# Audio tower on eight cores: Silu in place of tanh, masks as two factors of 64 rows, own tokens picked ahead of the queries, a new order

## The chip, the cores and the metric

The kernel runs on the 8 cores of one Trainium2 chip, four on each die. A core has TensorE (matrix products, with its own weight loads), VectorE, ScalarE, GpSimd and SyncE, which here issues most of the DMAs. A run's time is the device time of the slowest core in microseconds (us); the profile is of one execution, shown for its slowest core.

Two cores work on each of the four sequences. Both compute the first two blocks for the whole sequence, and each of them then takes the third block for three of the six tiles of 125 tokens (its "own" tokens). No core talks to another.

## What is computed

```python
def tok(x):                       # 4 sequences x 750 tokens x 192 features
    xe = x @ W_in.T               # 384 features
    xc = conv(xe, conv_w, padding 1, 4 taps) + conv_b
    h = silu(xc)
    y = (silu(h @ W_x.T) * silu(h @ W_z.T)) @ W_out.T
    return gamma * (y - mean) / (std + 1e-6) + beta
def attn(x):                      # 12 heads of 16, causal
    q, k, v = split(x @ w_attn.T + b_attn)
    return softmax(causal(q @ k.T / 4)) @ v @ w_proj.T + b_proj
def ffn(x):                       # 3 experts of 64, gate of the best two
    ys = [softmax(causal(qe @ ke.T / 8)) @ ve for e in range(3)]
    return (concat(ys) * gate) @ Wp + bp
h = tok(x)
h = h + attn(layernorm(h))
h = h + ffn(layernorm(h))
```

In expert 0 the queries pass a convolution of 3 taps over the tokens before the scores; expert 1 has 4 global keys, which the causal mask hides from all tokens that are returned.

## The kernel before

**Halves.** The 750 tokens are two halves (u = 0, 1) of three tiles of 125. A step is named by a key such as ("s1", g, u, i, v, p). The letters of `ORDER` (line 165 of the profile's kernel) merge the lanes of keys into one list, and each engine walks through that list and issues its part of each step. So the order on every engine is written out by hand, and a step that waits holds back all that stands behind it on its engine.

**First block.** `xe` is the product with W_in, `cv` the four taps of the convolution (ScalarE takes the first; VectorE the three others at line 1128, or, for the third group of 128 features, GpSimd at line 1403). Silu is x(1+tanh(x/2))/2: `th` takes the tanh on ScalarE, `h` the product on VectorE (line 1135), and the factor 2 is left in. `hs` splits the result into a rounded part and the rest, since the products with W_x and W_z (`xp`, line 712) are made as rounded x rounded + rounded x rest + rest x rounded. `xz` takes the second Silu the same way (tanh on ScalarE, line 1148 on VectorE), `g` multiplies the two branches on GpSimd (line 1420), `yp` is the product with W_out (line 721), and `m0`, `r0`, `n0` the normalisation with gamma and beta.

**Attention.** `n1`, `nt`: layernorm and transposes. `qk` makes queries and keys, `tp` (line 747) turns them so that a head's 64 rows (of two heads at once, rows 0 to 63 and 64 to 127) are the contraction. `s1` (line 766) computes the scores once with queries down and lets VectorE take the maximum of each row (line 1196, 42 reductions); the causal mask enters there as a product of the identity with a triangle of -1e30, on 125 rows (line 772). `mt`, `md`: the maxima are turned and come back by DMA as two more rows of the queries. `s2` (line 791) computes the scores again, transposed and less the maximum; ScalarE takes the exponent (line 1018), GpSimd zeroes what is above the diagonal (`cm`, line 1452), `pv` (line 810) multiplies by the values into two banks, and `ya`, `yt`, `ot`, `p` bring the result back and project it.

**Experts.** `no`, `n2`: layernorm and transposes. `fk` and `vg` make the keys, values and gate of all tokens, `fq` (line 849) the queries of the own tokens: each core multiplies both tiles of a pair by W, once times 1 and once times 0 (`own_columns`, and W scaled in `fz`), and adds them. `sf` (lines 867 to 883), `se`, `px`, `pf`: scores, exponents, transposes, product with the values. `p2` is the last product.

**Fillers.** `WARM` products of a zero tile at the start, and `WARMERS` ahead of some steps (lines 677, 687, 694), keep TensorE busy where it would wait.

Of the kernel before, what the change touches and what calls it, by code (L numbers as in the profile page):

```python
# [29 lines left out]
P, NT = 125, 6  # L30
# [12 lines left out]
WARM = 12  # L43
# [42 lines left out]
def products(u, g):  # L86
    m = []
    for i in keys_of(u):
        if i >= TT * u:
# [18 lines left out]
def lanes():  # L108
# [15 lines left out]
    for u in HALVES:  # L124
        m += [[("xe", k, u), ("cv", k, u), ("th", k, u), ("h", k, u), ("hs", k, u)] for k in range(MI)]
# [8 lines left out]
    for a in range(2):  # L134
        m += [[("fq", ALONE, a), ("ql", ALONE, a)]]
        m += [[("fq", PAIR, a), ("qc", 0, a), ("qc", 1, a), ("qc", 2, a), ("ql", 1, a), ("qh", a), ("ql", 0, a)]]
# [10 lines left out]
def merged(turns):  # L147
# [17 lines left out]
    aXacbzcbyYdAad2ebabe2acfcfbczyfZd2Ay2g2efAez2fAyzg2ABg2Bg2BCBCgCBC2D2gD3j2E3iE3jE2k2m2nE!nplnlnEnponHpno  # L165
    HoHoJop2I2MJMo2pLqMLqL2qWLWqMWLrW2LFpWrL2hLGLWMrMLW4rsMsWMsMW3MK2WsW2MNONW5ONMWONWN2WO2WOtWONOLt2W2N2ON2
    WOPtPW4NWP2&2PWMPWP3NWPW4Q3&5W3QW2QWQ2WQ3W%W6%uW4R2xRxv*R*w)S*)2w$V()V)2U2()T+2#2-,+-,.-2.#,#2.2#2-/#/:/
    2;./<=>3
# [34 lines left out]
def last_step(key):  # L203
# [5 lines left out]
    if key[0] == "yp":  # L209
        return ("n0", key[1])  # L210
    if key[0] == "sf" and key[1] == PAIR:
        return ("se", EORDER[-1], key[2])
# [10 lines left out]
def banks_in_turn():  # L223
# [3 lines left out]
    for n, key in enumerate(k for k in ORDER if in_ring(k)):  # L227
# [5 lines left out]
        for a in range(at, at + c):  # L233
# [7 lines left out]
CONV_BY_POOL = (2,)  # L241
TURNED_BY_ACT = ((0, 0), (1, 0), (0, 1), (1, 1))
COPIED_BY_DVE = (("ya", 0, 1), ("ya", 1, 1), ("ya", 2, 1), ("ot", 1), ("n2", 0), ("n2", 1),
                 ("fk", ALONE, 0), ("fk", PAIR, 0), ("fq", ALONE, 0), ("fq", PAIR, 0), ("qh", 0), ("vg", 0))


def kind(key):
# [6 lines left out]
    if key in COPIED_BY_DVE:  # L254
# [7 lines left out]
DONE_BY_TILE = ("n1", "no", "p2")  # L262
COUNT, KINDS = {}, {}
for _k in ORDER:
# [8 lines left out]
TANHS = [k for k in ORDER if k[0] == "th"]  # L273
# [9 lines left out]
O_VG = O_FQ + 2 * D  # L283
# [26 lines left out]
def audio_tower(nc, xt, w96, w128, cols, rows, out):  # L310
    with ExitStack() as ctx:
# [13 lines left out]
        mask_q = sb("mask_q", [P, P], BF16)  # L325
        mask_fq = sb("mask_fq", [P, 2 * P], BF16)
        expo = sb("expo", [P, len(CONSTS), TT])
        spacer = sb("spacer", [P, 8])
        warm = sb("warm", [128, BANK], BF16)
# [24 lines left out]
        with ExitStack() as stage:  # L354
# [7 lines left out]
            th = sb("th", [128, 2, HALF], stack=stage)  # L362
# [17 lines left out]
        qcon = sb("qcon", [HD, TT, P])  # L380
        own_w = sb("own_w", [P, (1 + E) * P * TT * (TT + 1)])
# [16 lines left out]
        def own_turned(e, j):  # L398
# [26 lines left out]
        stored = sem("stored")  # L425
        made = sem("made")
# [12 lines left out]
        def done(*key):  # L439
            return finished[kind(key)], COUNT[key] * (TT if key[0] in DONE_BY_TILE else 1)  # L440
# [36 lines left out]
        N_MADE = 6 + len(CONSTS)  # L477
# [1070 lines left out]
```

## Time and profile before

| | us |
|---|---|
| median of 3 runs | 183.24 (182.69 to 183.86) |
| profiled execution, its time | 183.29 |
| its span, slowest core (core 0) | 181.5 |
| spans of the eight cores | 178.2 to 181.5 |

The profiled execution's time and the median of the runs differ by less than 0.1 us. Busy shares of the slowest core: TensorE 165.5 us (91% of the span), VectorE 115.7 (64%), ScalarE 88.1 (49%), GpSimd 54.1 (30%). The chain that ended last lies on TensorE for 71% of the span, on VectorE for 16%, on ScalarE for 4% and on DMA for 4%. A matrix product's duration in the trace includes the way through the array, which overlaps with the next product; the step from one start to the next is what it costs.

### The profile page before, as it was taken

The page shows a single profiled execution, that of the slowest core. Times are in us where ns is not written, and L with a number is a line of the kernel's source. Part 1 is how long each engine was busy: PE and PEld are TensorE (multiplying, and loading weights), DVE is VectorE, ACT ScalarE, POOL GpSimd, SP SyncE. Part 2 cuts the span into 40 slices and gives each one's busy share as a digit, 9 for nine tenths or more (in the row PEclk, how much of TensorE's full clock was granted, in tenths as well). Part 3 has the DMA queues.
Part 4 walks back from the last instruction along what each step waited for, and adds up shares of the span by engine and source line. Part 5 has one row for each costly group of instructions (what it writes and reads, how often), then busy time and mean ns, then how long its engine had stood idle before and what let it go on. Part 6 is the DMA issues. An engine that isn't in the chain of part 4 may idle for free.

```text
span 181.5 us, 3212 instructions; the slowest of 8 cores (178.2 to 181.5 us)
## 1 busy us (share of the span) xinstructions
PE 165.5 (91%) x1123; PEld 115.2 (64%) x1128; DVE 115.7 (64%) x255; ACT 88.1 (49%) x147; POOL 54.1 (30%) x86
## 2 busy tenths in 40 slices
PE   7598799899999999989999999998988999989980
PEld 2253598779696765654757664644446867769970
DVE  5377975794456778899877877651036755678120
ACT  3047674315416742655367739788900412683520
POOL 7008268923613602016333003203150460200000
PEclk9879999999999999999999999999999999999996
DMA  3993740000000000000000000000000000000002
GB/s 92 197 287 63 201 98 0 4 2 0 2 4 0 2 6 3 0 8 6 0 4 5 3 3 4 3 3 5 0 4 0 0 0 2 4 0 0 4 0 63
DMA packets 6116, 4.90 MB, mean 27 GB/s; under 512 B 2863, under 2 KB 5784, under 8 KB 6101
## 3 DMA queue, kind: packets, MB, share of 16 engines
q1 hardware_dynamic: 5619, 4.29, 9.7%
q10 hardware_dynamic: 482, 0.41, 1.0%
q8 instruction: 10, 0.16, 0.4%
q14 instruction: 5, 0.04, 0.1%
HBM read 4.33 MB, written 0.36 MB: 26 GB/s over the span
## 4 chain that ended last, share of the span: by engine, by line
PE 71%; DVE 16%; ACT 4%; DMA 4%; issue 2%; POOL 1%; DVEq 0%; ACTq 0%
PE ps L810 8%; PE ps L712 8%; PE ps L766 7%; PE ps L791 6%; PE ps L643 6%; PE ps L652 6%; PE ps L747 4%; PE ps L735 4%; PE ps L772 4%; DMA xT<-xt_dram 4%; PE ps L849 3%; DVE mpart L1196 3%; PE ps L903 3%; PE ps L721 2%; PE ps L671 2%
## 5 line engine op out<-in xcount | busy, mean ns | idle before, releaser
L1018 ACT ACTIVATE pt<-ps 125x750 f32<-125x750 f32 (+2 forms) x42 | 31.8, 798 | 12.2 <-PE ps L791 11.6
L1196 DVE TENSOR_REDUCE mpart<-ps 125x2 f32<-125x750 f32 (+2 forms) x30 | 27.1, 937 | 4.8 <-PE ps L766 3.9
L712 PE MATMUL ps<-hs,ws 128*128 128x376 f32 x108 | 20.3, 341 | 2.1 <-ACT hs L972 1.0
L1452 POOL TENSOR_SCALAR_AFFINE_SELECT pt<-pt 125x500 f32<-125x500 f32 x18 | 11.4, 636 | 35.1 <-ACT pt L1018 35.0
L712 PEld LDWEIGHTS ps<-hs,ws 128*128 128x128 f32 x108 | 18.4, 188 | 3.6 <-issue 1.5
L766 PE MATMUL ps<-ks,qs 64*125 64x376 f32 (+2 forms) x108 | 17.4, 363 | 0.8 <-DVE mpart L1196 0.3
L810 PE MATMUL ps<-pt,vaug 125*32 125x375 f32 (+2 forms) x216 | 17.7, 418 | 0.0
L791 PE MATMUL ps<-qs,ks 64*125 64x376 f32 (+2 forms) x108 | 15.8, 354 | 0.3 <-DVE mpart L1196 0.3
L766 PEld LDWEIGHTS ps<-ks,qs 64*125 64x125 f32 x108 | 9.2, 181 | 9.3 <-issue 3.0
L791 PEld LDWEIGHTS ps<-qs,ks 64*125 64x125 f32 x108 | 8.7, 181 | 9.2 <-ACT pt L1018 3.9
L990 ACT ACTIVATE hn<-h,nb,rs 125x192 f32<-125x192 f32 x12 | 5.7, 539 | 14.8 <-DVE nb L1099 14.8
L1196 DVE TENSOR_REDUCE m<-ps 125x2 f32<-125x750 f32 (+2 forms) x12 | 11.0, 936 | 2.5 <-PE ps L772 2.4
L643 PE MATMUL ps<-xT,W 96*128 96x378 f32 x24 | 9.7, 563 | 1.8 <-DMA xT<-xt_dram 1.8
L1433 POOL TENSOR_TENSOR rs<-va,expo 125x3 f32<-125x3 f32 x4 | 3.4, 860 | 21.9 <-DVE va L1090 21.9
L747 PE MATMUL ps<-idf,stack 125*128 125x125 f32 x72 | 9.3, 274 | 0.4 <-DVE stack L1186 0.2
L652 PE MATMUL ps<-W,nT 96*125 96x192 f32 (+3 forms) x48 | 9.2, 339 | 0.0
L772 PE MATMUL ps<-mask_q,idb 125*125 125x250 bf16 (+1 forms) x48 | 9.1, 271 | 0.0
L1148 DVE SCALAR_TENSOR_TENSOR tg<-tg,ps 128x750 f32<-128x750 f32 x6 | 5.6, 931 | 5.3 <-ACT tg L978 5.3
L643 PEld LDWEIGHTS ps<-xT,W 96*128 96x128 f32 x24 | 5.2, 222 | 5.8 <-issue 4.0
L1403 POOL TENSOR_TENSOR cv<-cv,scaled 128x375 f32<-128x375 f32 x6 | 5.8, 972 | 10.0 <-ACT cv L953 9.7
L652 PEld LDWEIGHTS ps<-W,nT 96*125 96x125 f32 (+1 forms) x48 | 8.4, 187 | 0.6
L735 PE MATMUL ps<-W,nT 96*125 96x384 f32 (+1 forms) x24 | 8.7, 490 | 0.0
(191 smaller groups left out, 302.8 us busy)
## 6 DMA issues: line engine op xcount, KB each, us to landing
W<-w_dram SPq DMA_DIRECT2D x3, 384.0 KB, 8.9
R<-rows_dram SPq DMA_DIRECT2D x1, 626.5 KB
W<-w_dram SPq DMA_DIRECT2D x1, 432.0 KB, 10.9
W<-w_dram SPq DMA_DIRECT2D x1, 312.0 KB
W<-w_dram ACTq DMA_DIRECT2D x1, 288.0 KB, 4.5
W<-w_dram SPq DMA_DIRECT2D x1, 288.0 KB, 10.8
W<-w_dram SPq DMA_DIRECT2D x4, 72.0 KB
xT<-xt_dram SPq DMA_DIRECT2D x1, 282.8 KB, 6.5
```

The source lines that it names most:

```text
L643: mm = nc.tensor.matmul(d[0:m, 0:z_ - a], W[0:r, k, o:o + m], src[0:r, k, a:z_], start=(k == 0), stop=(k == NK - 1))
L652: mm = nc.tensor.matmul(d[0:P, step * t:step * t + width], src[0:w[k].shape[0], k, P * (first + t):P * (first + t + 1)], w[k], start=(k == ...
L712: mm = nc.tensor.matmul(d[:, BANK * s:BANK * s + FCUT], gated(wsum[a], n)[:, k, 128 * s:128 * (s + 1)], hsum[low][:, k, u], start=(k == a ...
L735: mm = nc.tensor.matmul(d[0:P, 0:2 * D], nT[0:rows_in, k, P * t:P * (t + 1)], W[0:rows_in, k, O_QK:O_QK + 2 * D], start=(k == 0), stop=(k ...
L747: mm = nc.tensor.transpose(d[:, BANK * n + P * t:BANK * n + P * (t + 1)], src, idf[0:P, 0:P])
L766: mm = nc.tensor.matmul(d[0:P, c:c + n + n % 2], qs[r, PAIRS * g + p + k, tile_columns(i)], ks[r, PAIRS * g + p + k, columns(HALF * v, n)] ...
L772: mm = nc.tensor.matmul(diag, idb[0:P, 0:P], mask_q[:, :].unsqueeze(1).to_broadcast([P, pairs, P]), start=False, stop=True)
L791: mm = nc.tensor.matmul(d[0:P, c:c + w.stop - w.start], ks[r, n, tile_columns(i)], qs[r, n, w], start=True, stop=True)
L810: mm = nc.tensor.matmul(acc[VS * h:VS * (h + 1), o + c:o + HALF], vaug[:, i, HG * g + h, :], heads_pt[:, slot, h, c:HALF], start=(i == 0), ...
L1018: ins = nc.scalar.activation(heads_pt[:, n % PSLOTS, h:h + heads, a:HALF].rearrange("p (k o) c -> p o k c", o=2), ring(key)[0:P, :].rearra ...
L1196: ins = nc.vector.tensor_reduce(dst, ring(key)[0:P, :].rearrange("p (o k c) -> p o k c", o=2, k=pairs)[:, :, :, 0:n], AX.X, ALU.max)
L1452: ins = nc.gpsimd.affine_select(out=diag, in_=diag, compare_op=ALU.is_ge, fill=0.0, base=0, pattern=[[0, HG], [1, P]], channel_multiplier=-1)
```

## The change

- **Silu.** `th` is the ScalarE function Silu, written back to `cv`; `h` is gone. `xz` is one Silu on ScalarE, without VectorE. `g` is on VectorE for all six. A table load for the exponent follows the last `xz`.
- **W_in** arrives in two transfers: 128 columns from ScalarE's queue, the other 256 from SyncE's, behind the first half of x.
- **Residual.** h0 enters the projection of the second half (`p`, 1) as a product with the identity (line 891). VectorE takes the statistics from that bank, copies it to h1 later, and normalises the third tile, which ScalarE did.
- **Masks.** A mask is two products in 64-row form, `both` x `beyond` and `first` x `between`, two tokens of the diagonal block to a row (`masked`, line 711), in place of one of 125 rows. Two diagonal tiles of `s2` get their mask that way too, and their `cm` is gone. GpSimd builds four tiles at the start in ten selects, where it built one in one.
- **Own tokens.** `sl` picks them ahead of `fq` into `own_nT` (ScalarE or VectorE, then VectorE), and `fq` multiplies once.
- **Order.** `ORDER` is new, and the fillers are others: 13 at the start, none of the 7 that stood before the first `xp`.

```diff
-WARM = 12
+WARM = 13
+MASKED_BY_PE = ((2, 1, 4), (2, 1, 5))
-        m += [[("xe", k, u), ("cv", k, u), ("th", k, u), ("h", k, u), ("hs", k, u)] for k in range(MI)]
+        m += [[("xe", k, u), ("cv", k, u), ("th", k, u), ("hs", k, u)] for k in range(MI)]
-    aXacbzcbyYdAad2ebabe2acfcfbczyfZd2Ay2g2efAez2fAyzg2ABg2Bg2BCBCgCBC2D2gD3j2E3iE3jE2k2m2nE!nplnlnEnponHpno
+    a2bcXbczya2zbYdbc2ZAd2e2d2eyAfe2y2f4AgAg2B2z2g6B2CBCD2C2DCD2gE6j3Eik2l2n!nhEmEFonmoEpn2Hp2H2np2GnoIo2KIL
...
-WARMERS = {('xp', 0, 0, 0): 7, ('p', 1): 3, ('xp', 1, 1, 0): 4, ('yt', 2, 1): 2, ('ot', 1): 2,
-           ('tp', 0, 0, 0): 3, ('s1', 0, 1, 4, 0, 0): 1, ('s2', 0, 0, 0, 0): 1, ('px', 2, 2): 1, ('px', 1, 0): 1}
+WARMERS = {('xp', 1, 1, 0): 5, ('s1', 0, 1, 3, 0, 1): 2, ('yt', 1, 0): 1, ('s2', 0, 0, 0, 2): 1,
+           ('px', 1, 1): 1, ('s2', 1, 0, 2, 0): 1, ('s1', 1, 1, 5, 1, 0): 1, ('ot', 1): 1, ('yt', 2, 1): 1,
+           ('px', 2, 2): 1}
...
+            sp.dma_start(W[0:KH, :, O_IN + 128:O_QK], w96[:, :, O_IN + 128:O_QK]).then_inc(w_in[1], 16)
...
+            def masked(diag, factors, copies):
+                for n, (a, b) in enumerate(factors):
+                    for o in range(2):
+                        r = slice(64 * o, 64 * o + 64)
+                        mm = nc.tensor.matmul(diag[o], a[r, :], b[r, :].unsqueeze(1).to_broadcast([64, copies, b.shape[-1]]),
+                                              start=False, stop=(n == 1))
+                return mm
...
-                            mm = nc.tensor.matmul(diag, idb[0:P, 0:P], mask_q[:, :].unsqueeze(1).to_broadcast([P, pairs, P]),
-                                                  start=False, stop=True)
+                        mm = masked(diag, ((both, beyond), (first, between)), pairs)
...
+                        for t in range(TT):
+                            nc.tensor.matmul(d[0:P, BANK * t:BANK * t + D], idf[0:P, 0:P], h0[:, TT * u + t, :], start=True, stop=False)
...
-                        for role in range(2):
-                            src = own_columns(role, a, r, k)
-                            mm = nc.tensor.matmul(d[0:m, 0:(1 + a) * (P + 2)], W[0:r, k, o + D * role:o + D * role + m], src,
-                                                  start=(k == role == 0), stop=(k == role == 1))
+                    mm = by_feature(d, o, m, own_nT[:, :, tile_pairs(a), :].rearrange("p k j c -> p k (j c)"), 0, (1 + a) * (P + 2), bias=1)
...
-                    ins = nc.scalar.activation(th[:, n % 2, :], cv[:, k, half(u)], ACT.Tanh, scale=0.5)
+                    ins = nc.scalar.activation(cv[:, k, half(u)], cv[:, k, half(u)], ACT.Silu)
...
+                    ins = nc.scalar.activation(tg[:, n % 3], pair(ring(("xp", *key[1:], 0)), 128), ACT.Silu)
...
-                elif what == "h":
-                    _, k, u = key
-                    dve.wait_ge(*done("th", k, u))
-                    ins = nc.vector.scalar_tensor_tensor(cv[:, k, half(u)], th[:, TANHS.index(("th", k, u)) % 2, :], 1.0,
-                                                         cv[:, k, half(u)], ALU.add, ALU.mult)
...
-            select(mask_q[:, :], 0, -1, 1, NEG).then_inc(made, 1)
+            for o in range(2):
+                r = slice(64 * o, 64 * o + 64)
+                then(select(first[r, :], 0, 1, -2, 1.0, ALU.not_equal))
+                for b in range(2):
+                    then(select(both[r, :], -b, 1, -2, 1.0, ALU.not_equal))
+                select(beyond[r, :], 1, -1, 2, NEG).then_inc(made, 1)
+                select(between[r, :], -1, 1, -2, NEG, ALU.not_equal).then_inc(made, 1)
+                pool.wait_ge(made, 5 + 2 * (o + 1))
```

VectorE waits for all these tiles (`N_MADE`) before its first step of the order, in both kernels.

**VectorE, first steps of the order.** cv are the taps and the product of the first Silu, ws the split of W_x and W_z, hs the split of its result. Before:

```order
L1116 TENSOR_SCALAR mask_fq<-tri_q,Cc 125x125
L1117 TENSOR_SCALAR mask_fq<-tri_q,Cc 125x125
L1139 CAST ws<-W 128x3x256
L1140 TENSOR_TENSOR ws<-W,ws 128x3x256
L1128 SCALAR_TENSOR_TENSOR cv<-ps,Cc,cv 128x375 x6
L1135 SCALAR_TENSOR_TENSOR cv<-th,cv 128x375 x2
L1144 TENSOR_TENSOR hs<-cv,hs 128x375
L1135 SCALAR_TENSOR_TENSOR cv<-th,cv 128x375
L1144 TENSOR_TENSOR hs<-cv,hs 128x375 x2
```

Now:

```order
L1189 SCALAR_TENSOR_TENSOR cv<-ps,Cc,cv 128x375 x3
L1195 CAST ws<-W 128x3x256
L1196 TENSOR_TENSOR ws<-W,ws 128x3x256
L1189 SCALAR_TENSOR_TENSOR cv<-ps,Cc,cv 128x375 x3
L1200 TENSOR_TENSOR hs<-cv,hs 128x375
L1189 SCALAR_TENSOR_TENSOR cv<-ps,Cc,cv 128x375 x3
L1200 TENSOR_TENSOR hs<-cv,hs 128x375 x2
```

The two early products for the own tokens' mask are gone, the taps of the first group stand ahead of the weights' split, the three products of the tanh are gone, and the taps of a group of the second half stand between the splits.

**TensorE, scores of the first half.** `ks,qs` are the scores, `W,nT` the queries and keys of the second half's tiles. Before:

```order
L766 MATMUL ps<-ks,qs 125x376 x2
L772 MATMUL ps<-mask_q,idb 125x125 x2
L766 MATMUL ps<-ks,qs 125x250 x4
L772 MATMUL ps<-mask_q,idb 125x2x125 x2
L735 MATMUL ps<-W,nT 125x384 x2
L766 MATMUL ps<-ks,qs 125x376 x2
L772 MATMUL ps<-mask_q,idb 125x125 x2
L735 MATMUL ps<-W,nT 125x384 x2
L766 MATMUL ps<-ks,qs 125x376 x2
L772 MATMUL ps<-mask_q,idb 125x125 x2
L747 MATMUL ps<-idf,stack 128x125 x6
```

Now:

```order
L823 MATMUL ps<-ks,qs 125x376 x2
L711 MATMUL ps<-beyond,both 125x125 x2
L711 MATMUL ps<-between,first 125x125 x2
L792 MATMUL ps<-W,nT 125x384 x2
L823 MATMUL ps<-ks,qs 125x250 x4
L711 MATMUL ps<-beyond,both 125x2x125 x2
L711 MATMUL ps<-between,first 125x2x125 x2
L823 MATMUL ps<-ks,qs 125x376 x2
L711 MATMUL ps<-beyond,both 125x125 x2
L711 MATMUL ps<-between,first 125x125 x2
L792 MATMUL ps<-W,nT 125x384 x4
```

Each pair of mask products has become two pairs, whose operands have 64 rows, and the work around them is in another order.

**TensorE, from the last products with the values to the transposes of the experts' input.** `idf,ysb` and `idf,yna` are transposes, `W,yT` the projection, `W,nT` with 224 columns values and gate, `h,idf` the residual, `ka,qa` and `kb,qa` the first own tile's scores of expert 2. Before:

```order
L694 MATMUL ps<-warm 128x512 x2
L819 MATMUL ps<-idf,ysb 125x128 x3
L694 MATMUL ps<-warm 128x512 x2
L671 MATMUL ps<-idf,yna 96x125 x6
L694 MATMUL ps<-warm 128x512 x3
L652 MATMUL ps<-W,yT 125x192 x6
L643 MATMUL ps<-nT,W 128x375 x2
L652 MATMUL ps<-W,nT 125x224 x6
L867 MATMUL ps<-ka,qa 125x250
L868 MATMUL ps<-kb,qa 125x250
L869 MATMUL ps<-mask_fq,idb 125x250
L671 MATMUL ps<-idf,hn 96x125 x6
```

Now:

```order
L925 MATMUL ps<-ka,qa 125x250
L926 MATMUL ps<-kb,qa 125x250
L927 MATMUL ps<-mask_fq,idb 125x250
L750 MATMUL ps<-warm 128x512
L878 MATMUL ps<-idf,ysb 125x128 x3
L750 MATMUL ps<-warm 128x512
L727 MATMUL ps<-idf,yna 96x125 x6
L949 MATMUL ps<-idf,own_w 125x125 x2
L891 MATMUL ps<-h,idf 125x192 x3
L699 MATMUL ps<-W,yT 125x192 x6
L699 MATMUL ps<-W,nT 125x224 x6
L727 MATMUL ps<-idf,hn 96x125 x6
```

The scores of the first own tile have moved ahead of the first wait, two fillers stand where seven did, and the residual stands ahead of the projection.

## Rows read from the trace of the kernel before

**Rows 1.** Cores: span, mean granted clock of TensorE.
```profile
core 0: 181.5 us, clock 0.983
...
core 7: 178.2 us, clock 0.996
```

**Rows 2.** Chain that ended last, slowest core: start us, us, engine, tile, line, count.
```profile
0.80 6.51 DMA xT<-xt_dram
...
16.56 3.12 DVE cv L1135 x2
...
22.08 8.24 PE ps L712 x48
...
55.89 2.86 PE ps L747 x24
```

**Rows 3.** Timeline of TensorE, 30 to 34.6 us: start, us; idle before in brackets.
```profile
31.58 1.21 PE L721 MATMUL ps<-W,gT 128*125 128x192 f32 x6 [0.30 <-POOL gT L1420]
33.55 1.21 PE L721 MATMUL ps<-W,gT 128*125 128x192 f32 x6 [0.76 <-POOL gT L1420]
```

**Rows 4.** Timeline of GpSimd, 2.9 to 4.6 us.
```profile
3.29 0.20 POOL L1389 MEMSET tri_q<- 125x125 f32 x1
3.55 0.20 POOL L1390 MEMSET mask_q<- 125x125 bf16 x1
3.90 0.29 POOL L1367 TENSOR_SCALAR_AFFINE_SELECT tri_q<-tri_q 125x125 f32<-125x125 f32 x1
```

**Rows 5.** Timeline of VectorE, 9.9 to 11.5 us.
```profile
9.94 0.69 DVE L1139 CAST ws<-W 128x768 fp32r<-128x768 f32 x1 [1.91 <-DMA W<-w_dram]
10.66 0.96 DVE L1140 TENSOR_TENSOR ws<-W,ws 128x768 fp32r<-128x768 f32 x1
```

**Rows 6.** Groups by form: busy us, mean ns, idle before.
```profile
L1128 DVE SCALAR_TENSOR_TENSOR cv<-ps,Cc,cv 128x375 f32<-128x375 f32 x12 | 7.2, 607 | 1.5 <-ACT cv L953 1.2
...
L1144 DVE TENSOR_TENSOR hs<-cv,hs 128x375 fp32r<-128x375 f32 x3 | 1.6, 540 | 0.1
...
L936 ACT ACT_TABLE_LOAD x1 | 1.3, 1283 | 2.2 <-issue 2.2
```

**Rows 7.** Core 3, window after its waits: busy us (count) per engine, clock, DMA.
```profile
18.00:21.40 3.40, 3.40 (x8) 2.25 (x7) 3.16 (x7) 2.14 (x4) 1.19 (x1) 0.50 0.57 165
```

**Rows 8.** Timeline of TensorE, scores and masks of the first half.
```profile
64.19 0.50 PE L766 MATMUL ps<-ks,qs 64*125 64x250 f32 x4
64.61 0.43 PE L772 MATMUL ps<-mask_q,idb 125*125 125x250 bf16 x2
64.97 0.43 PE L766 MATMUL ps<-ks,qs 64*125 64x126 f32 x4
```

**Rows 9.** Timeline of TensorE, scores and masks of the second half.
```profile
86.72 0.33 PE L772 MATMUL ps<-mask_q,idb 125*125 125x125 bf16 x2
86.98 0.43 PE L766 MATMUL ps<-ks,qs 64*125 64x376 f32 x2
87.35 0.33 PE L772 MATMUL ps<-mask_q,idb 125*125 125x125 bf16 x2
```

**Rows 10.** Timeline of TensorE, three pairs of scores in a row.
```profile
123.88 0.78 PE L791 MATMUL ps<-qs,ks 64*125 64x376 f32 x6
124.59 0.84 PE L810 MATMUL ps<-pt,vaug 125*32 125x250 f32 x16
```

**Rows 11.** Chain, own queries and the projection of the second half.
```profile
117.20 1.09 PE ps L849 x8
...
137.61 2.19 PE ps L652 x12
...
145.68 1.95 PE ps L849 x8
```

**Rows 12.** Window in attention: busy us (count) of PE, PEld, DVE, ACT, POOL; clock, DMA.
```profile
78.00:90.00 12.00, 11.67 (x95) 7.22 (x97) 10.88 (x15) 5.00 (x7) 5.26 (x6) 1.00 0.02 5
```

**Rows 13.** Window of the slowest core around the second half's projection, same columns.
```profile
133.60:138.00 4.40, 3.26 (x17) 1.81 (x17) 2.07 (x4) 0.00 (x0) 0.52 (x1) 1.00 0.01 4
```

More of the change, by code:

```diff
@@ L88, in products @@
     for i in keys_of(u):
-        if i >= TT * u:
+        if i >= TT * u and (g, u, i) not in MASKED_BY_PE:
             m.append(("cm", g, u, i))
@@ L282 @@
 O_FQ = O_FQK + 256
[L283 removed]
+O_VG = O_FQ + D
 O_WP = O_VG + D + GH
@@ L324, in audio_tower @@
         tri_q = sb("tri_q", [P, P])
-        mask_q = sb("mask_q", [P, P], BF16)
+        both = sb("both", [128, P], BF16)
+        first = sb("first", [128, P], BF16)
+        beyond = sb("beyond", [128, P], BF16)
+        between = sb("between", [128, P], BF16)
+        beyond_fq = sb("beyond_fq", [128, 2 * P], BF16)
+        between_fq = sb("between_fq", [128, 2 * P], BF16)
         mask_fq = sb("mask_fq", [P, 2 * P], BF16)
@@ L425, in audio_tower @@
         stored = sem("stored")
+        kept = sem("kept")
+        picked = [sem(f"picked{a}") for a in range(2)]
+        last_normed = sem("last_normed")
         made = sem("made")
@@ L725, in _ @@
                     pe.wait_ge(made, N_MADE)
-                    mm = turned(d, hn, TT * u, done("n1", u))
+                    mm = turned(d, hn, TT * u, [tile_of(done("n1", u), t) for t in range(TT)])
                 elif what == "qk":
@@ L791, in _ @@
                         mm = nc.tensor.matmul(d[0:P, c:c + w.stop - w.start], ks[r, n, tile_columns(i)], qs[r, n, w],
-                                              start=True, stop=True)
+                                              start=(k < 2 or (g, u, i) not in MASKED_BY_PE), stop=((g, u, i) not in MASKED_BY_PE))
+                    if (g, u, i) in MASKED_BY_PE:
+                        diag = [d[0:P, BANK * o:BANK * (o + 1)].rearrange("p (k c) -> p k c", k=2)[:, :, 0:P] for o in range(2)]
+                        mm = masked(diag, ((beyond, both), (between, first)), 2)
                 elif what == "pv":
@@ L1025, in _ @@
                     ins = high_keys(act, key)
+                elif what == "sl" and key not in COPIED_BY_DVE:
+                    for u in range(1 + key[1]):
+                        act.wait_ge(*done("n2", u))
+                    first_role(key).then_inc(picked[key[1]], 1)
                 elif what == "fq" and key not in COPIED_BY_DVE:
@@ L1114, in _ @@
             dve.wait_ge(made, N_MADE)
-            own = [Cc[0:P, C_OWN + k:C_OWN + k + 1] for k in range(3)]
-            nc.vector.tensor_scalar(mask_fq[:, 0:P], tri_q[:, :], own[0], 0.0, ALU.mult, ALU.add).then_inc(masks, 1)
-            nc.vector.tensor_scalar(mask_fq[:, P:2 * P], tri_q[:, :], own[1], own[2], ALU.mult, ALU.add).then_inc(masks, 1)
+            own = [Cc[0:P, C_OWN + k:C_OWN + k + 1] for k in range(2)]
             for key in ORDER:
@@ L1389, in _ @@
             then(nc.gpsimd.memset(tri_q[:, :], 0.0))
-            then(nc.gpsimd.memset(mask_q[:, :], 0.0))
+            for t in (both, first, beyond, between):
+                then(nc.gpsimd.memset(t[:, :], 0.0))
             select(tri_q[:, :], 0, -1, 1, NEG).then_inc(made, 1)
-            select(mask_q[:, :], 0, -1, 1, NEG).then_inc(made, 1)
+            for o in range(2):
[6 more added lines that the diff above has]
+                pool.wait_ge(made, 5 + 2 * (o + 1))
             for n, v in enumerate(CONSTS):
```

178 lines of the change are left out of this document (109 added, 69 removed).

## The prediction, made blind

> **What bounds the kernel now.** I read the page's chain first: 71% of it is TensorE, 16% VectorE. Then the chain in order of time, to find the stretches where TensorE waits. It is not TensorE until the stream of products with W_x and W_z begins at 22.08 us [rows 2]: x lands at 7.3, then VectorE works through its steps, of which the tanh's products alone are 3.12 us [rows 2]. From 22.08 to the end TensorE is nearly full, with waits under 1 us each, two of them ahead of the last products with W_out [rows 3] and three around the projection of the second half, where it is busy for 3.26 of 4.40 us and seven of the products in there are fillers [rows 13]. So two things pay: whatever lets the stream begin earlier, one for one, and whatever shortens TensorE's own list behind it. The third reading is the neighbour: from 78 to 90 us VectorE is busy for 10.88 of 12.00 us [rows 12], so there TensorE cannot get much faster alone. Core 7 spans 3.3 us less than core 0 [rows 1]; the work is the same on both, so I put the difference to when its inputs land.
>
> The sum goes against the profiled execution, 183.3 us, which is 1.8 more than its span; the median of the runs is the same number.
>
> **The start.** VectorE now waits for GpSimd's mask tiles. GpSimd's chained fills are 0.26 us apart and the first select comes 0.35 after the last fill [rows 4]; with five fills and eleven selects of 0.35 each (0.29 and a hand-over, an estimate) the last tile is ready at 3.29 + 1.04 + 0.35 + 3.85 + 0.2 = 8.7 us. That is a new wait, and it ends behind x and the first product with W_in, so the split of W_in into two transfers earns nothing of its own: x lands at 7.3 now [rows 2], perhaps 1 us earlier then, and both are hidden by the 8.7. From there VectorE does three taps (3 x 0.61), the weights' split (0.69 + 0.96), three taps, hs 0.54, three taps, and hs twice [rows 5, 6]: 8.7 us, and 0.3 for hand-overs, so 17.7 us. ScalarE's Silus and copies lie beside it: the tanh had the same shape and I take Silu at its price. Then 38 products of the first half's stream are left (two of the third group, 36 of the two other outputs); 48 take 8.24 us [rows 2], so 38 take 6.5, and the stream ends at 24.2 us where it ended at 30.3: **-6.1**. By parts: 3.1 + 0.5 for the tanh's products gone, the rest is that the taps no longer wait behind the weights' split and ScalarE, and that core 0 started late on a cold clock, which a fixed start at 8.7 evens out.
>
> **First block, end.** The gate is now ScalarE, then 0.5 us on VectorE (priced as hs, the same shape [rows 6]), in place of ScalarE, VectorE and GpSimd in turn; the two other products with W_out cover it. The waits of 0.30 and 0.76 us [rows 3] go: **-1.1**. The three fillers ahead of `tp` and the wait behind them go, one filler comes: **-0.6**. The table load for the exponent, 1.28 us [rows 6], is new; it lies between the last gate and the copy for `qk`, while TensorE does the transposes and nine products with W_out (2.9 us); without that cover it would cost all of it.
>
> **TensorE behind 55.89 us.** Five terms.
> - Changes of shape. Three pairs of 64-row scores in a row take 0.71 us, one pair alone 0.37 [rows 9, 10]; a further pair is 0.17, so one stay in the 64-row form costs 0.20 beyond its columns, and about 0.1 more in the last 125-row product ahead of it (estimate: two masks of 125 columns last 0.26 until the next scores [rows 9], a third of 0.17 each for the columns, and the rest). That is 0.15 a change. The order has 111 changes of shape behind this point before and 92 now, since a mask between two scores is none any more: **-2.8**.
> - The masks themselves. A pair took 0.36 (250 columns) or 0.26 (125) [rows 8, 9], less the 0.1 counted above: 15 x 0.26 + 12 x 0.16 = 5.8 us. Now each is two steps, by columns 0.11 or 0.06 a step from the 0.17, and there are two more in place of GpSimd's: 17 x 0.23 + 12 x 0.11 = 5.2: **-0.6**.
> - Queries of the own tokens. Eight products took 1.09 us and 1.95 us [rows 11], two sets of each: 6.1 us. Half goes: **-3.0**. The picking (`sl`, two VectorE steps and one more) lies behind other keys and values on TensorE.
> - The residual adds six of what is twelve for 2.19 us [rows 11]: **+1.1**, inside the wait for the copy of the turned heads.
> - Fillers: eleven before, ten now, **-0.3**.
>
> Sum -5.6. The waits around the projection, 1.1 us [rows 13], fall to about 0.5, since scores moved ahead and the residual fill them; but behind the projection only values (2.3 us) cover the chain of statistics, power, shift and scaling, which I put at 3.0, where keys, values and scores cover it now: a wait of 0.3 more on balance with all of it, so **-0.3** in all.
>
> **What is not had.** TensorE's start has longer gaps than now (no fillers before the first `xp`), and core 3 shows the price: after its waits it ran a stretch of 3.4 us at 0.50, that is at 1.2 in place of 2.4 GHz [rows 7]. I count it once: half of 3.4 us, **+1.7**. And where VectorE is at 10.88 of 12 [rows 12], its 42 reductions are as they were; of the gain there I take back **+1.3**.
>
> -6.1 - 1.1 - 0.6 - 5.6 - 0.3 + 1.7 + 1.3 = -10.7. Forecast: 183.3 - 10.7 = **172.6 us**.
>
> **A rule against it.** The three pairs of rows 10 all use rows 0 to 63 and 64 to 127, and the second and third follow 0.17 apart, which is their columns: their weights were loaded beside the pair ahead. The Trainium skill, "TensorE: Matmul & The Clock Gate", Part 3, says that a weight load overlaps products in flight only when its row group differs. By it each step of the masks would pay for its load, and as the page puts a load at columns / 1.2 ns, 58 steps would add an estimated 6.0 us. The trace disagrees with that rule in 64-row form. It is a rival all the same, because the masks' weights are bf16 and no row shows bf16 in that form.
>
> **Rivals.**
> - *VectorE or the hand-over through banks bounds attention.* For it: rows 12. Against: from 56 us on TensorE hardly waits for it. The 3.4 us of the masks' two terms go, less the 1.3 already taken back, and some new waits of 1 us: 172.6 + 3.1 = 175.7 us.
> - *The start is not so early*, because GpSimd's selects take twice 0.35 or the weights' split waits for W_x behind the second part of W_in (the split starts at 9.94 now, on its landing [rows 5]): 3.9 us later in the first case, 176.5 us.
> - *Loads beside the masks are not hidden*: half of the 0.20 of an entry, the other half being the way out, on each of 58 steps is 5.8 us: 178.4 us. It is the skill's rule as a mechanism of this kernel.
> - *Slower:* the two halves of a mask pair do not run side by side, and each of the 116 products is like an entry, 0.20 us. 23.2 in place of 5.2 us makes 190.6 us. It decides from 0.14 us a product on. Against it: a further pair of scores, two times 376 columns, takes 0.17 [rows 10], no more than a single product of 376 columns in the stream with W_x (8.24 us for 48 [rows 2]).
> - *The change does not do what it says:* the taps of the second half now stand between the splits of the first. If they wait for their ScalarE step, the stream waits too: up to 1.8 us, 174.4 us. It lies in the range of the forecast.
>
> **Chances.** Forecast with its own range of 168.5 to 175: 0.57. VectorE 0.16, start 0.14, loads 0.05, slower 0.03, and 0.05 for what I do not see, mostly gains that are lost. The low end is the sum without the cold stretch, without the 1.3 taken back and with 1 us more from x. The range reaches over the first two rivals and to the edge of the third: 168.5 to 178.5 us. A measurement of this kernel tells about 1% from no change. Faster by more 0.94, within it 0.03, slower 0.03.
>
> **What would show it.** The last product of the first half's stream near 24 us on every core (6 us earlier; if only 3, the start is the rival's), and VectorE's first tap near 8.7, ended by GpSimd. No wait ahead of the products with W_out. `tp` near 48 us. A mask between two scores in two steps of 0.11 or 0.06, with no 0.36 at either side; steps of 0.2 speak for the rule. `fq` with half its products. A window after 55 us with VectorE above 95% and TensorE waiting for reductions speaks for the first rival. The prediction is wrong if a stretch of 3 us or more of new waits stands anywhere behind the stream, most likely around the transposes for the experts.

## The result, and the profile after

The changed kernel takes 175.12 us (median of four runs, 174.87 to 175.43); the kernel before took 183.36 in the runs beside it. The ratio is 0.9554, with a 95% interval of 0.9516 to 0.9591: 8.2 us faster. The forecast was 172.6, so the gain of 10.7 us was put 2.5 us too high; 175.12 lies in the range of 168.5 to 178.5, and 0.1 us above the forecast's own part of it, which ends at 175. Executions in which the cores of a die ran slower as a whole are left out of the ratios and of the differences given below. The profiled execution took 174.88 us, 1.7 more than its span of 173.2.

The cores come first, as they did for the kernel before [rows 1]. Each row is a core's span and its mean granted clock.

```profile
core 0: 173.1 us, clock 0.999
...
core 4: 173.2 us, clock 1.000
...
core 7: 173.0 us, clock 0.996
```

All eight cores now lie between 172.9 and 173.2 us. Before, they lay between 178.2 and 181.5. So the slowest core gained 8.3 us and the fastest 5.3: **3.0 us of the gain is evenness**, since the time is that of the slowest core. I had priced only core 0.

Next the chain that ended last, on core 4: start us, us, engine, tile, line, count.

```profile
8.56 0.26 POOL between L1443
9.11 0.62 DVE cv L1189
...
16.93 3.21 DVE hs L1200 x2
20.18 6.77 PE ps L769 x38
26.96 3.00 PE ps L778 x18
...
41.42 3.17 PE ps L778 x18
...
51.25 2.56 PE ps L804 x24
```

L769 are the products with W_x and W_z (L712 before), L778 those with W_out, L804 `tp`. Against rows 2: the first half's stream ends at 26.96 where it ended at 30.32 (22.08 + 8.24), `tp` starts at 51.25 where it started at 55.89, and what is behind `tp` has 121.95 us of the span where it had 125.6. So 3.4 us came from the start, 1.3 from the rest of the first block and 3.6 from behind `tp`; the prediction had 4.4 (6.1 less 1.7), 1.7 and 4.6 (5.6 and 0.3, less 1.3).

These compare the slowest cores. On core 7, the fastest before, the first products with W_out have hardly moved (before, then now):

```profile
27.12 1.14 PE L721 MATMUL ps<-W,gT 128*125 128x192 f32 x6
```
```profile
26.74 3.16 PE L778 MATMUL ps<-W,gT 128*125 128x192 f32 x18
```

So of the 3.4 us at the start 3.0 are the evenness, and only 0.4 is a stream that ends earlier on every core.

**The line that does not fit** is `hs` x2 with 3.21 us. It was priced at 0.54 each [rows 6]. The timelines of VectorE and of GpSimd show what lay beside it (start, us, engine, line, operation; idle before in brackets).

```profile
14.32 0.80 DVE L1200 TENSOR_TENSOR hs<-cv,hs 128x375 fp32r<-128x375 f32 x1
15.05 1.88 DVE L1189 SCALAR_TENSOR_TENSOR cv<-ps,Cc,cv 128x375 f32<-128x375 f32 x3
16.85 3.28 DVE L1200 TENSOR_TENSOR hs<-cv,hs 128x375 fp32r<-128x375 f32 x2
```
```profile
12.68 3.15 POOL L1488 TENSOR_TENSOR cv<-cv,scaled 128x375 f32<-128x375 f32 x3 [3.67 <-ACT cv L1010]
15.79 1.83 POOL L1495 TENSOR_TENSOR ws<-W,ws 128x768 fp32r<-128x768 f32 x1
17.87 1.86 POOL L1495 TENSOR_TENSOR ws<-W,ws 128x768 fp32r<-128x768 f32 x1 [0.25 <-ACT ws L1021]
```

GpSimd's two subtractions end at 17.62 and 19.73; the second and third `hs`, of 1.18 and 2.18 us, end at 18.03 (16.85 + 1.18) and 20.13, 0.4 us behind each, however long they had stood there. The three taps at 15.05 take 1.88 us, as everywhere (0.607 each in rows 6), although GpSimd is busy beside them too. They read one input from PSUM; `hs` reads both from SBUF.

The wait for GpSimd's tiles is the other line of the start. Some of the selects of 64 rows are longer apart than the 0.35 us I took for them.

```profile
7.83 0.30 POOL L1443 TENSOR_SCALAR_AFFINE_SELECT both<-both 64x125 bf16<-64x125 bf16 x1
8.27 0.30 POOL L1443 TENSOR_SCALAR_AFFINE_SELECT beyond<-beyond 64x125 bf16<-64x125 bf16 x1
```

They stand 0.44 us apart where each waits for the one before and 0.25 where it doesn't, 0.38 in the mean, and the first tap starts at 9.11 us in place of 8.7.

### The profile page after: what moved, and what is told of

Same layout as the page of the kernel before. It is cut to its first block, busy times and chain, and to the rows that moved or that the text cites. A ratio compares the mean times of both kernels' runs of the same rounds, so it can differ in the third digit from the quotient of the medians.

```text
span 173.2 us, 3313 instructions; the slowest of 8 cores (172.9 to 173.2 us)
## 1 busy us (share of the span) xinstructions
PE 159.0 (92%) x1171; PEld 112.5 (65%) x1171; DVE 112.8 (65%) x251; ACT 90.2 (52%) x149; POOL 51.1 (29%) x94
## 4 chain that ended last, share of the span: by engine, by line
PE 71%; DVE 16%; POOL 4%; ACT 3%; issue 3%; POOLq 0%; DVEq 0%; ACTq 0%
PE ps L769 9%; PE ps L869 9%; PE ps L823 6%; PE ps L699 6%; PE ps L846 6%; PE ps L804 5%; PE ps L960 5%; PE ps L690 4%; PE ps L778 4%; DVE mpart L1248 3%; DVE cv L1189 3%; PE ps L949 3%; PE ps L711 2%; PE ps L792 2%; PE ps L727 2%
## 5 line engine op out<-in xcount | busy, mean ns | idle before, releaser
L769 PE MATMUL ps<-hs,ws 128*128 128x376 f32 x108 | 20.4, 342 | 1.7 <-DVE hs L1200 1.1
L1534 POOL TENSOR_SCALAR_AFFINE_SELECT pt<-pt 125x500 f32<-125x500 f32 x16 | 10.1, 639 | 39.6 <-ACT pt L1077 39.6
L769 PEld LDWEIGHTS ps<-hs,ws 128*128 128x128 f32 x108 | 18.4, 188 | 3.5 <-DVE hs L1200 1.8
L823 PE MATMUL ps<-ks,qs 64*125 64x376 f32 (+2 forms) x108 | 17.8, 364 | 0.8 <-ACT pt L1077 0.3
L823 PEld LDWEIGHTS ps<-ks,qs 64*125 64x125 f32 x108 | 9.2, 181 | 8.5 <-issue 3.6
L1189 DVE SCALAR_TENSOR_TENSOR cv<-ps,Cc,cv 128x375 f32<-128x375 f32 x12 | 7.3, 607 | 3.9 <-POOL expo L1479 3.6
L804 PE MATMUL ps<-idf,stack 125*128 125x125 f32 x72 | 9.2, 275 | 0.0
L587 DVE TENSOR_TENSOR gT<-tg 128x375 f32<-128x375 f32 x6 | 3.6, 600 | 8.2 <-ACT tg L1032 8.2
L690 PE MATMUL ps<-xT,W 96*128 96x378 f32 x24 | 8.2, 483 | 0.8 <-DMA xT<-xt_dram 0.8
L1120 ACT ACTIVATE own_w<-ps,mf 125x250 f32<-125x250 f32 (+2 forms) x9 | 6.1, 674 | 5.2 <-DVE mf L1405 3.9
```

Source lines behind the costliest of these rows:

```text
L690: mm = nc.tensor.matmul(d[0:m, 0:z_ - a], W[0:r, k, o:o + m], src[0:r, k, a:z_], start=(k == 0), stop=(k == NK - 1))
L769: mm = nc.tensor.matmul(d[:, BANK * s:BANK * s + FCUT], gated(wsum[a], n)[:, k, 128 * s:128 * (s + 1)], hsum[low][:, k, u], start=(k == a ...
L804: mm = nc.tensor.transpose(d[:, BANK * n + P * t:BANK * n + P * (t + 1)], src, idf[0:P, 0:P])
L823: mm = nc.tensor.matmul(d[0:P, c:c + n + n % 2], qs[r, PAIRS * g + p + k, tile_columns(i)], ks[r, PAIRS * g + p + k, columns(HALF * v, n)] ...
L1189: ins = nc.vector.scalar_tensor_tensor(cv[:, k, half(u)], ring(("xe", k, u))[:, t:t + HALF], Cc[:, w + t:w + t + 1], cv[:, k, half(u)], AL ...
L1534: ins = nc.gpsimd.affine_select(out=diag, in_=diag, compare_op=ALU.is_ge, fill=0.0, base=0, pattern=[[0, HG], [1, P]], channel_multiplier=-1)
```

## Experiments

"After" is the changed kernel, 175.12 us, with a fastest core of 172.9 us. The fastest core's span is given each time: it repeats within 0.2 us from run to run, while the slowest one moves with the start.

**e1: GpSimd's subtraction in pieces.**

```diff
-ins = nc.gpsimd.tensor_tensor(gated(wsum[1], n), gated(W3, n), gated(wsum[0], n), ALU.subtract)
+for k in range(MI):
+    for c in (slice(0, 128), slice(128, 256)):
+        ins = nc.gpsimd.tensor_tensor(gated(wsum[1], n)[:, k, c], gated(W3, n)[:, k, c], gated(wsum[0], n)[:, k, c], ALU.subtract)
```

> GpSimd's two subtractions that split W_x (128x768, 1.85 us each) are cut into six pieces of 128x128 each; nothing else changes. Theory (port): VectorE's hs, whose two inputs both lie in SBUF, cannot start while a GpSimd instruction of that kind runs, so it waits for the end of one: in the changed kernel the second hs ends 0.41 us after GpSimd's first subtraction and the third 0.45 us after the second one. With pieces of 0.31 to 0.4 us two hs take 1.1 to 1.9 us in place of 3.28, the stream with W_x begins near 18.6 in place of 20.2 and the kernel takes 173.6 us. Rival (shared bandwidth): both engines slow each other in proportion to their overlap; the pieces overlap as before, hs stays at 3.2 us for two and the time at 175.1. Second rival: the gain is lost in a new wait of the stream for the weights' split of the second or third group, 174.5.

Measured 174.69 us (174.11 to 174.81), fastest core 171.5. VectorE and GpSimd on core 4:

```profile
16.63 1.27 DVE L1200 TENSOR_TENSOR hs<-cv,hs 128x375 fp32r<-128x375 f32 x2
15.78 6.09 POOL L1497 TENSOR_TENSOR ws<-W,ws 128x128 fp32r<-128x128 f32 x12 [0.16 <-ACT ws L1021]
```

Two `hs` fall from 3.28 to 1.27 us although GpSimd now works beside them for longer (12 pieces in 6.09 us, where two whole ones took 3.7). Sharing in proportion is out: what decides is how long one GpSimd instruction is. The first products with W_out start at 25.4 to 25.9 us on six cores, in place of 26.7, and these six gained 0.9 to 1.4 us. The chain of core 4 shows why no more arrived (L690 are products with W_in):

```profile
14.52 1.26 PE ps L769 x6
15.78 1.27 PE ps L690 x4
17.05 2.06 PE ps L769 x12
...
19.30 6.39 PE ps L769 x36
25.69 2.93 PE ps L778 x18
```

From 14.52 us on it is TensorE's own work: `hs` is no longer waited for, and the only wait is one of 0.19 us for GpSimd's split at 19.11, a small part of the second rival. The 2.2 us that three `hs` lost (4.08 to 1.84) moved the stream's end by 1.3.

The time gained only 0.4, because two cores, 0 and 7, lost it again (173.1 and 173.0 us). The window of core 0 and that of core 1 (busy us and count of PE, PEld, DVE, ACT, POOL; clock; DMA):

```profile
14.60:18.00 3.40, 3.40 (x9) 2.79 (x10) 3.17 (x6) 3.12 (x6) 3.23 (x5) 0.50 0.22 54
```
```profile
14.60:18.00 3.40, 3.40 (x17) 2.77 (x18) 3.33 (x6) 3.12 (x6) 3.25 (x6) 1.00 0.23 53
```

For 3.4 us core 0 had 1.2 GHz and did 9 products, where core 1 did 17 at 2.4 GHz. Core 0's TensorE had been idle for 1.5 us before, until the first product with W_x at 14.47, and core 7's for 1.9, longer than the others' (0.9 to 1.4).

The Trainium skill, "SBUF — State Buffer", section "Who interferes with whom", states that a VectorE instruction with two SBUF inputs contends with a GpSimd instruction that reads SBUF, and that the second to issue is held for the whole of the first. The traces agree: an end 0.4 us behind GpSimd's each time, no effect on the taps with one input in PSUM, and the fall with the pieces.

**e2: VectorE waits for GpSimd's first five tiles only**, and **e3: e1 and e2 together.**

```diff
-            dve.wait_ge(made, N_MADE)
+            dve.wait_ge(made, 5)
```

> VectorE waits only for GpSimd's fifth tile (its select ends at 5.0 us) and no longer for all mask tiles. Theory: ScalarE's first step ends at 8.6 us, so the first tap moves from 9.11 to 8.6, and as the chain behind it is VectorE's own up to the second hs, whose end is set by GpSimd's subtraction, of the 0.5 us between 0.0 and 0.5 arrive: 174.6 to 175.1 us. Rival (the wait evens out the cores): without it the cores spread again by the landing of their inputs, as before (178.2 to 181.5 us), and the slowest core is no better or up to 1 us worse.

> The edits of e1 and e2 together. Theory: the two are independent once the port no longer sets the end of hs: stream near 18.1 us, 173.1 us. If the spread of the cores returns without the wait: span of the cores 1 to 3 us apart, 174 us.

e2: 175.34 us (175.05 to 175.39), fastest core 172.3. e3: 173.71 us (173.58 to 173.92), fastest core 170.9, slowest 172.2. Without the wait VectorE starts between 8.1 and 9.3 us, as the inputs land, and the cores spread over 1.3 us; the slowest is no faster. So the wait costs the fast cores 0.6 us and the time nothing. With e1's pieces as well, the time falls by 1.4: this is the best kernel of the study, together with e8 and e9, and 5.3% under the kernel before (ratio 0.9467, 0.9425 to 0.9509).

**e4: W_in in one transfer again**, all else as after.

> W_in comes again in one transfer, from ScalarE's queue; all else as in the changed kernel. My prediction held that the split of W_in earns nothing of its own, because the wait for GpSimd's tiles until 9.1 us hides it: then 175.1 us, within 0.3. Rival (the split is what keeps TensorE warm and x early): the first products with W_in start 0.5 to 2 us later on some cores, a stretch at half clock returns on some, and the slowest core loses 1 to 3 us: 176 to 178.

Measured 176.4 us (175.93 to 177.0; 176.7 with the execution of 178.63); fastest core 172.9 as after. TensorE on core 5, e4 first and after second:

```profile
7.53 1.83 PE L689 MATMUL ps<-xT,W 96*128 96x378 f32 x5 [1.08 <-DMA xT<-xt_dram]
```
```profile
5.88 3.41 PE L690 MATMUL ps<-xT,W 96*128 96x378 f32 x10
```

With the whole of W_in ahead, x lands up to 1.6 us later on some cores, past what the 9.1 us hide. The slowest core of a run has 174.2 us or more in place of 173.1 to 173.7. The rival holds: the split is worth about 1.3 us of the time and nothing of the fastest core.

Three cores of e4 (1, 4 and 7) have a stretch at half clock. Core 1:

```profile
14.90:18.30 3.40, 3.40 (x10) 2.52 (x9) 3.33 (x5) 2.82 (x6) 2.96 (x3) 0.50 0.61 200
```

It cost them nothing: they span 172.9, 173.1 and 172.9 us, no more than core 2 with 173.1, which has none. TensorE catches up while it would wait for `hs`.

**e5: the masks of the first scores in one product of 125 rows again** (24 pairs), in the changed order.

```diff
-mm = masked(diag, ((both, beyond), (first, between)), pairs)
+for o in range(2):
+    mm = nc.tensor.matmul(diag[o], idb[0:P, 0:P], mask_q[:, :].unsqueeze(1).to_broadcast([P, pairs, P]), start=False, stop=True)
```

> The masks of the first scores are again one product of 125 rows for each of the two banks (identity times mask, 24 pairs of them), in the place where the two factors stand now; the order and all else are as in the changed kernel, the mask of 125 rows is made by GpSimd behind the other tiles. Theory of the prediction: a change of shape costs 0.15 us and the masks themselves 0.6 more, so together about 3.4 us come back: 178.5. The sums of TensorE's start-to-start times by form before and after differ by only 2.3 us for masks, scores and own scores together, so by them about 2.3: 177.4. Rival (VectorE or the banks bound attention): under 1 us comes back, 175.1 to 176. Rival (the factors cost more than they save): the kernel becomes faster.

Measured 177.61 us, fastest core 175.2: 2.5 us more. The chain of core 0 shows the same stretch, after first, then e5 (L805 and L804 are `tp`, L824 and L823 scores, L711 and L831 masks):

```profile
53.76 0.36 PE ps L823 x4
54.12 0.22 PE ps L711 x4
54.34 0.26 PE ps L823 x4
54.60 0.22 PE ps L711 x4
54.82 0.82 PE ps L804 x6
55.64 0.36 PE ps L823 x4
```
```profile
53.81 0.36 PE ps L824 x4
54.17 0.36 PE ps L831 x2
54.53 0.43 PE ps L824 x4
54.95 0.36 PE ps L831 x2
55.31 0.64 PE ps L805 x6
55.95 0.36 PE ps L824 x4
```

From the first scores to the next ones it is 1.88 us for two masks with factors and 2.14 without: 0.13 a mask. From the first `tp` on, TensorE's rows hold 98 changes of shape (of rows or columns) after, 122 in e5 and 116 in the kernel before. Summed from start to start, the 108 products of the first scores take 13.8 and 16.1 us, so the 24 further changes cost 0.10 us each; the masks themselves differ by 0.9, and 0.7 us of it all is taken back by shorter waits elsewhere. The Trainium skill, "TensorEngine Tiling (Array Packing)", section "Key Properties", says that changing the mode drains TensorE; the trace agrees, with 0.10 us a change.

**e6: each mask in factors laid on twice.**

```diff
-for n, (a, b) in enumerate(factors):
+for n, (a, b) in enumerate(factors + factors):
```

> Each mask in two factors is laid on twice (minus 2e30 in place of minus 1e30), so each of the 29 masks takes four steps in place of two. By columns (0.11 us a step for 250 columns, 0.06 for 125) it adds 5.2 us: 180.3. By the rule that the loads of the factors are not hidden, each step costs up to 0.20: plus 11 us, 186. If VectorE bounds attention: under 3 us, 178.

Measured 179.06 us, fastest core 176.7: 3.9 us for 58 further steps, 0.07 each. The chain at the place shown above:

```profile
54.17 0.43 PE ps L711 x8
54.60 0.23 PE ps L823 x4
```

A step is 0.11 us for 250 columns and 0.05 for 125, in proportion to the columns, with nothing on top for its load. By the rule that the prediction weighed a step would cost up to 0.20 us and the time would be 186, as expected above; so that rival is out for bf16 too. By columns the 58 steps make 34 x 0.107 + 24 x 0.054 = 4.9 us; what is missing of it is taken up by shorter waits in attention.

**e7: the queries of the own tokens computed twice.**

```diff
-mm = by_feature(d, o, m, own_nT[...], 0, (1 + a) * (P + 2), bias=1)
+for _ in range(2):
+    mm = by_feature(d, o, m, own_nT[...], 0, (1 + a) * (P + 2), bias=1)
```

> The 16 products that make the queries of the own tokens are issued twice, the second time over the first, so as many products as before the change. The term of the prediction was 3.0 us; start to start they take 3.19 us in the changed kernel. Theory: TensorE bounds both places, plus 2.8 to 3.2 us: 178.1. Rival (the chain of statistics and of own queries through VectorE covers part): plus 1.5 to 2.2, 177.

Measured 177.26 us, fastest core 174.9: 2.1 us. TensorE is 2.6 us later behind the last of them, and 2.0 later from 149.8 us on. What lies between is this wait in the chain of after:

```profile
147.64 1.34 DVE ql L1355
148.98 0.47 DVE kl L1316
149.45 0.35 issue
149.79 0.94 PE ps L938 x6
```

TensorE waits for VectorE's low parts of queries and keys there, 0.47 us in its own timeline; more products ahead of it fill that wait.

**e8: e3, and e9: e1, with five fillers ahead of the first product with W_x.**

```diff
+WARMERS = {('xp', 0, 0, 0): 5, ...
```

> e3 with five fillers ahead of the first product with W_x, where TensorE idles 1.0 to 1.5 us. Theory: in e1 the two slowest cores lost 1.4 us to a stretch of 3.4 us at clock 0.50 that began right behind this idle time; the fillers (0.22 us each) keep the clock up and delay nothing: time as e3, 173.7, or up to 0.5 better where such a stretch was in its runs. Rival: the fillers are late on the cores whose x lands late and push the first product back: up to 0.5 worse.

> e1 (six pieces) with five fillers ahead of the first product with W_x; VectorE waits for all of GpSimd's tiles as in the changed kernel. Theory: in e1 six cores spanned 171.5 to 172.2 us and two 173.0, which lost 1.4 us to a stretch of 3.4 us at clock 0.50 from 14.6 us on; the fillers stand in the idle time ahead of that stretch and remove it: all cores near 171.6, time 173.3, 1.4 below e1's. Rival (the stretch comes for another reason): again one or two cores near 173, 174.7.

e9: 173.75 us (173.54 to 174.0), fastest core 171.5, slowest 171.8 to 172.3 in its four runs. No core has a half-clock stretch before its end; in e1 the slowest core had 172.4 to 173.1. The time fell by 0.9 where I expected 1.4: the slowest core now is one whose x lands late (core 4 of the profiled run, first product with W_in at 6.77 us, VectorE at 9.33). e8: 173.82 us (173.4 to 174.1), as e3, whose cores had no such stretch to lose.

**e10: the residual of the second half on VectorE again.**

```diff
-for t in range(TT):
-    nc.tensor.matmul(d[0:P, BANK * t:BANK * t + D], idf[0:P, 0:P], h0[:, TT * u + t, :], start=True, stop=False)
...
+then(nc.vector.tensor_tensor(h1[:, i, :], ring(key)[0:P, BANK * t:BANK * t + D], h0[:, i, :], ALU.add))
```

> The residual of the second half is added by VectorE from PSUM again, tile by tile ahead of the statistics, as before the change; TensorE's six products with the identity (0.98 us) and the copy of h1 go. Theory of the prediction: the six products cost 1.1 us inside the wait for the copy of the turned heads, so taking them away gives less than 1 us there, and the chain behind the projection grows by the sum of the last tile (0.34 to 0.36 us, by the rows before): 175.1 to 175.5 us. Rival (TensorE is the bound there, nothing is hidden): 174.2. Second rival (the sums hold up all three statistics): plus 1 us, 176.1.

Measured 175.70 us (175.54 to 175.9), fastest core 173.4 in place of 172.9: 0.5 to 0.6 us slower, between the expectations. TensorE on core 1 of e10, the projection and the transposes behind it:

```profile
132.14 2.19 PE L699 MATMUL ps<-W,yT 96*125 96x192 f32 x12 [0.90 <-DVE yT L568]
...
137.73 0.98 PE L727 MATMUL ps<-idf,hn 125*96 125x125 f32 x6 [1.12 <-ACT hn L1042]
```

In after the same core starts them at 132.09 and 137.25 us. So the products with the identity cost nothing, as they lie in the wait for the heads' copy (0.90 us without them), and the way through VectorE to the transposes is 0.4 us shorter with them.

**e11: the kernel before with e1's pieces**, and **e12: the kernel before with W_in in two transfers.**

> The kernel before, with GpSimd's two subtractions that split W_x cut into six pieces of 128x128 each. Theory (port): in it the second of the tanh's products on VectorE ends at 19.7 us, 0.4 behind GpSimd's subtraction, for the same reason as hs in the changed kernel; with pieces it ends near 17.7, the stream with W_x begins 1 to 1.6 us earlier and the kernel takes 181.9 us. So part of what the prediction priced as the tanh's product (3.12 us for two and more) was a wait for GpSimd. Rival: the time stays at 183.3, because ScalarE's steps set the end there.

> The kernel before, with W_in in two transfers as in the change (128 columns on ScalarE's queue, the other 256 on SyncE's behind x); nothing else. Theory (the split evens out the start): the first product with W_in starts within 6.8 us on every core in place of up to 7.9, VectorE's first step is earlier by as much, and fewer cores have a stretch at half clock; the fastest core stays at 178.1, the slowest comes to 179.5 to 180.5 and the time to 181.3 to 182.3, as e4 lost 1.3 to 1.6 when the split was undone. Rival (the waits of the before kernel, not the landing of W_in, set spread and clock): slowest core 181 to 182 and 183.3 as before, and the evenness of the changed kernel comes from GpSimd's tiles alone.

e11: 183.34 us over all ten executions, ratio 0.9963 (0.9897 to 1.0029), no difference that can be told. Locally the theory holds. VectorE on core 7, before and e11:

```profile
13.59 3.06 DVE L1135 SCALAR_TENSOR_TENSOR cv<-th,cv 128x375 f32<-128x375 f32 x2
```
```profile
13.30 1.84 DVE L1135 SCALAR_TENSOR_TENSOR cv<-th,cv 128x375 f32<-128x375 f32 x2
```

The fastest core of a run fell from about 178.2 to 177.2 us, but in most runs one or more cores still had 180.5 to 182. In the profiled one this is core 2, with 6.8 us at half clock from 7.6 us on: 181.7 us, where core 5, whose first product with W_in was as late (7.58 against 7.64) and whose clock stayed up, has 178.9. e12: 182.18 us over all seven; the ratio is 0.9962 with an interval of 0.9898 to 1.0026, so a gain isn't shown by the times. In its profile TensorE's first product with W_in starts between 5.5 and 6.3 us on all cores, where it was 6.1 to 7.9, and the cores span 178.3 to 179.0. The fastest core is the same. Both say that the slowest core of the kernel before was set by its start, by when its inputs land and by the clock that it is granted there; neither part alone mends it in every run.

## Why the prediction was off by 2.5 us

- **The end of the stream, 24.2 us forecast, 26.96 measured.** Two steps failed. The first is "hs 0.54 ... and hs twice": these durations were from rows 6, in which GpSimd happened to be idle beside `hs`, and 3.28 + 0.80 us came where 1.62 stood. The second is that the 38 products left were put behind VectorE's last step alone. TensorE first had 16 others and four more with W_in to do, and by e1's chain it could not begin the 38 before 18.8 us, whatever `hs` cost. So of the miss of 2.8, 1.3 is `hs` behind GpSimd's instructions (26.96 against 25.69 in e1), 0.4 is the late first tap, and the 1.1 that is left is TensorE's own list. The row that should have warned me of the first stood in rows 2: the two tanh's products at 3.12 us, which I read as their cost. Their neighbours of the same shape took 0.54, and with the pieces of e11 1.2 us of the pair went away. So Silu removed less of VectorE's work than I counted, and the wait moved to the next instruction of that kind.
- **The cold stretch, 1.7 us forecast.** No core has one in the profile of after. It would have cost nothing there: e4, whose `hs` end as late, has three of them for free. With e1's earlier stream it did cost 1.4 us, on two cores, and in the four runs with fillers no core shows one (e9). That the start as a whole is only 1.0 us off is therefore partly luck: the stream was 2.8 too late, and the 1.7 did not come.
- **"The split of W_in earns nothing of its own."** Wrong: e4 shows about 1.3 us. I had looked at core 0 and one landing; what counts is the core whose x is last.
- **Even cores.** The place of the new wait was right. It levels the cores, but not alone: their spans lie 1.3 us apart without it (e2), 1.3 with W_in in one transfer (e4) and 0.3 with both. And the 3.3 us between cores 0 and 7 of the kernel before I had put to the landing of the inputs. Their first products with W_in are 1.3 us apart (7.44 and 6.17); the rest is the clock, shown here for core 0 and then core 7:

```profile
7.60:11.00 3.40, 3.40 (x7) 1.80 (x7) 1.45 (x4) 0.66 (x1) 0.00 (x0) 0.54 1.02 249
```
```profile
7.60:11.00 3.40, 3.40 (x13) 1.99 (x12) 2.55 (x4) 2.69 (x6) 0.00 (x0) 1.00 0.96 270
```

  Cores 3, 4 and 5 had such a stretch too, later in the start. Core 7 read beside core 0 would have told that most of the gain at the start is evenness.
- **End of the first block.** The first products with W_out have no wait any more, as forecast; the second ones wait 0.29 us for the gate. 1.3 for 1.7 forecast. The table load lies at 41.34 us beside the products with W_out, and costs nothing; Silu takes 0.52 and 0.80 us, as the tanh did.
- **Changes of shape and masks, 3.4 us forecast.** The mechanism was right and the term mis-sized: e5 gives 2.5. A change costs 0.10, not 0.15 us. TensorE's own work differs by 3.2, and 0.7 of that falls into waits.
- **Queries, 3.0 us forecast.** From start to start they took 5.8 us before and take 3.2 now, 2.6 less on TensorE; 2.1 arrive by e7, and the rest of the gain went into the wait for VectorE at 149.8.
- **Residual, 1.1 us to pay.** The products take 0.98 us, all of it in a wait that would be there anyway, and the whole is a gain of 0.5 (e10). The sum had the price in one term and the wait that hides it in another.
- **The waits around the projection, 1.1 us [rows 13], forecast to fall by 0.3 on balance.** They are 1.25 us now. The scores and the fillers do not cover the wait for the normalised heads (`yna`), and the chain of statistics ends 0.66 late, where I had said 0.3 more; the residual does cover the wait ahead of the projection.

```profile
130.28 0.81 PE L727 MATMUL ps<-idf,yna 125*96 125x125 f32 x6 [0.59 <-DVE yna L1266]
137.28 0.98 PE L727 MATMUL ps<-idf,hn 125*96 125x125 f32 x6 [0.66 <-ACT hn L1049]
```

- **What VectorE takes back, 1.3 us.** Not tested by itself. e5 and e6 show 0.7 and 1.0 us of 3.2 and 4.9 taken up by waits, which is about its size. Since the greater part of what they add to TensorE comes out in the time, this is not the rival in which VectorE sets the pace.

The tested parts behind `tp` make 2.5 + 2.1 + 0.5 = 5.1 us, and 3.6 were had. Two masks that moved from GpSimd to TensorE cost 0.45 us in its rows, and the fillers take 0.3 more than before. The remaining 0.8 us, in the new order and its waits (those above among them), was not tested by itself. The six changes of shape by which e5, the new order, exceeds the kernel before (122 against 116) would be 0.6 of it at 0.10 each, an estimate.

The time came close to two rivals (175.7 and 176.5), by the mechanism of neither. The second was right that the start would be late, by 2.8 us where it had 3.9, but of its two causes only the selects played a part, within the 0.4 us of the late first tap.

## What to carry to other kernels

Before a duration is taken from a group of rows, see what the other engines did beside each of its instructions; a mean that is several times that of a neighbour of the same shape is a wait in disguise. Where a program runs on all cores, compare the stages of the fastest and the slowest one: here 3.0 of 8.2 us came from evenness alone. Where a step is said to end a wait, add up also what the waiting engine has to do by itself: the later of the two ends counts. If a critical VectorE step has both inputs in SBUF, keep GpSimd's instructions beside it short, or elsewhere in time.

## What the runs showed of the hardware

- A VectorE split of 128x375 with two SBUF inputs ends 0.4 us behind GpSimd's subtraction of 128x768, whatever its own start (3.28 us for two that take 0.54 each alone); the taps, with one input in PSUM, take 0.6 each beside GpSimd as well.
- A GpSimd subtraction of 128x768 takes 1.85 us; six of 128x128 take 2.6 to 4.4 us in its rows, by what VectorE does beside them.
- In 64-row form a further pair of bf16 products costs 0.05 us for 125 columns and 0.11 for 250; a change of form costs 0.10.
- TensorE ran 3.4 us at 1.2 GHz behind its idle time ahead of the first product with W_x on two cores of e1, which had idled 1.5 and 1.9 us, and on three of e4 (1.8 to 2.0 us). In the profile of after, cores that idled 1.5 and 1.7 us at the same place kept 2.4 GHz.
